# Softmax denominators summed and inverted over all partitions by way of DMA, scaling on GpSimd, residual rows recomputed instead of stored

## The chip, the cores and the metric

One core of a Trainium2 chip. The time is device time of one execution in microseconds (us). Lines such as L546 are lines of the kernel before.

## What is computed

A transformer block on x of 16 sequences by 512 tokens by 256 channels, in float32:

```
x  = input;  xn = layernorm(x)
out = x + attention(xn) + expert_ffn(xn)

attention(xn): h = layernorm(xn) * g + b
  c_q = h @ w_down_q.T;  c_kv = h @ w_down_kv.T        # 128 latent channels each
  q, k, v = up-projections, 16 heads of 64; q, k rotated by position (RoPE)
  attn = softmax(q k^T / 8);  out = concat(attn @ v) @ w_out.T + xn
expert_ffn(xn): scores = layernorm(xn)*g + b @ centroids.T   # 8 experts
  each expert takes its 1024 best tokens of those left, in turn (exact top-k)
  h = layernorm(routed) -> w1 -> gelu -> w2; result + xn, back in token order
```

## The kernel before

**Three stages**, one after the other, each with its own block per engine: SP issues most DMAs, PE multiplies, ACT, DVE and GpSimd (POOL) do the rest. Order on an engine is the written order, and engines meet at semaphores.

**First stage** (`layer_norm_stage`, L36): four groups of four sequences. DVE takes statistics of x, GpSimd computes from them per token a factor and two base numbers (`rows`), and for each token two rows are made: `zb[..., 0:D]`, the twice normalised row (DVE, L147), and `zb[..., D:2D]`, the base row x + 2*xn, that is x times one number plus another (ACT, L204). Both go to `rows_scratch` in DRAM (L103). The load of the next group's x waits for both. PE and ACT make the routing scores of the experts along with it.

**Attention stage** (`attention_stage`, L252): 16 sequences, each with 8 pairs of heads, so 128 pairs, numbered g. PE's part of pair p is written out at L637 to L663: the maxima matmuls of the next pair (L546, four times, into `mb`, at_maxima), the projections of k and q of the pair after next (`project`, into `xb`, at_mixed), the scores of this pair (L564, L565, into a ring of two), the products with V (L575, into `po`, at_out) and the denominators (L587). Each maxima matmul waits until DVE has reduced the one before it (L933). The rotation of k and q (DVE L940, an exchange of odd and even rows by DMA L417 and L418, a sum on GpSimd L1050 and L1056) is followed by a split into a rounded part (ACT L727, L730) and a rest (DVE L924 and L929, GpSimd L1043), and SP moves the parts to their places (`stack`, L431, L432). In the same loop DVE works through the experts' top-k by bits, one step a pair: `route_ask` (L825 to L828) and `route_take` (L835 to L837), in seven rounds of two sequences; in the last two sequences GpSimd writes the order to DRAM (L1063).

**Softmax denominators before.** PE sums the exponentials by a matmul with ones into `xb`, in four groups of 32 partitions (two heads by two halves of the keys). DVE turns them by a transpose of 32x32 blocks (`den_rows`, L948), PE merges the halves by a matmul with a constant (`den_merged`, L594), DVE takes the reciprocals (L952), transposes back (L954) and scales at_out into `oT` (`normalise`, L961). All of this for pair p-1 stands in pair p, for the last pair of a sequence behind it. At the sequence's end PE multiplies the eight `oT` by `wo` (`out_pair`, L615) into `mb`, DVE adds the base row (`zr`, loaded from the scratch at L463) at L1006, and SP stores it.

`xb` is one bank used in a fixed order by projections, denominators, merge and routing sums; each use waits for the read of the one before (`x_read`). The order of a pair on DVE:

```
                    route_first(i, xs, last_two, PAIRS * odd + p)
...
                        den_rows(xs, g - 1, p - 1)
...
                    red(0)
                    turn("k")
                    red(1)
                    turn("q")
...
                        reciprocals(xs, g - 1, p - 1)
                        normalise(b, last, g - 1, p - 1)
                    red(2)
```

**Third stage** (`ffn_stage`): the experts, with rows gathered and scattered by the order. It isn't touched.

Of the kernel before, what the change touches and what calls it, by code (L numbers as in the profile page):

```python
# [35 lines left out]
def layer_norm_stage(nc, t, a, B):  # L36
# [8 lines left out]
    with ExitStack() as c:  # L45
# [13 lines left out]
        zb = sb("ln_zb", [P, GB, TQ, 2 * D])  # L59
# [28 lines left out]
        def _(sp):  # L88
# [25 lines left out]
        def _(dve):  # L114
# [25 lines left out]
            def body(i, last_group):  # L140
                if last_group:
                    round_weights()
                dve.wait_ge(sem["rows_ready"], i + 1)
                for k in range(GB):
                    dve.wait_ge(sem[f"stored{k}"], 16 * i + 16)
                    for q in range(TQ):
                        last = nc.vector.tensor_scalar(zb[:, k, q, 0:D], x[:, k, q], mv[:, k, q, 0:1],  # L147
# [49 lines left out]
        def _(act):  # L197
            with act.Fori(0, B // GB) as i:
                act.wait_ge(sem["rows_ready"], i + 1)
                for j in range(GB + 1):  # L200
                    if j < GB:
                        act.wait_ge(sem[f"stored{j}"], 16 * i + 16)
                        for q in range(TQ):
                            last = nc.scalar.activation(zb[:, j, q, D:2 * D], x[:, j, q], ACT.Identity,  # L204
                                                        bias=rows[:, 2, j, q:q + 1], scale=rows[:, 1, j, q:q + 1])
                        last.then_inc(sem["base_ready"], 1)
                    if j:
                        k = j - 1
                        act.wait_ge(sem["zt_full"], GB * i + k + 1)
                        act.wait_ge(sem["score_full"], GB * i + k + 1)  # L210
                        for kd in range(KD):
                            last = nc.scalar.activation(normT[:, k % 2, kd], ps_z[:, k % 2, kd], ACT.Identity,
                                                        bias=t["ffn_b"][:, kd:kd + 1], scale=t["ffn_g"][:, kd:kd + 1])
                        last.then_inc(sem["norm_ready"], 1)
# [37 lines left out]
def attention_stage(nc, t, a, B):  # L252
# [18 lines left out]
    with ExitStack() as c:  # L271
# [31 lines left out]
        w = sb("rt_work", [P, 10, NT])  # L303
# [28 lines left out]
        rec_step = sem("rec_step")  # L332
        h32_ready, hhi_ready, hlo_ready = sem("h32_ready"), sem("hhi_ready"), sem("hlo_ready")
        c32_ready, chi_ready, clo_ready = sem("c32_ready"), sem("chi_ready"), sem("clo_ready")
        z_loaded, res_loaded, res_stored, reload = sem("z_loaded"), sem("res_loaded"), sem("res_stored"), sem("reload")
        rt_step, rt_count, rt_list, rt_rows, rt_scattered = [
# [5 lines left out]
        PV0, O0, OUT0, STORED0 = 2, 1, 1, 16  # L342
# [16 lines left out]
        def x_order(kind):  # L359

            order = []
            for p in range(PAIRS):
                ahead = p + 2 < PAIRS or kind != "odd_last"
                order += [("k", p + 2), ("q", p + 2)] if ahead else []
                order += [("sum", p - 1)] if p else []
# [3 lines left out]
            return order + [("sum", PAIRS - 1)]  # L369
# [35 lines left out]
        def _(sp):  # L405
# [34 lines left out]

            def body(i, odd, last_two):
                b, last = 2 * i + odd, last_two and odd == 1
                xs = x_uses(i, odd, last_two)
                for p in range(PAIRS):
# [4 lines left out]
                    if not last or p + 1 < PAIRS:  # L449
                        stack(g + 1, p + 1, 1)  # L450
                    if not last or p + 2 < PAIRS:
                        for what in ("k", "q"):
                            cross(x_at(xs, (what, p + 2)), what, g + 2)
# [5 lines left out]
                    if p == 5:  # L459
# [3 lines left out]
                        sp.dma_start(zr[:], t["rows_by_seq"][b][:, :, D:2 * D]).then_inc(res_loaded, 16)  # L463
# [16 lines left out]
        def _(pe):  # L480
# [110 lines left out]
            def den_merged(xs, p):  # L591

# [925 lines left out]
```

## Time and profile before

| | |
|---|---|
| median of 3 runs | 3257.4 us (3252.59 to 3260.29) |
| profiled execution | 3254.7 us, its span 3252.8 us |
| busy: PE / DVE / ACT / GpSimd | 2807.8 / 2105.6 / 1174.9 / 871.4 us |
| share of the span | 86% / 65% / 36% / 27% |
| mean granted TensorE clock | 0.914 |
| DMA, mean over the span | 72 GB/s |
| first, attention, third stage | about 140, 2633 and 479 us |

Busy time is time in an instruction; an engine that waits at a semaphore isn't busy. Each group of instructions also has the idle time of its engine ahead of it and the instruction whose end closed it. A granted clock of 1.00 is 2.4 GHz, of 0.50 1.2 GHz, and a stretch's number is a mean over it.

### The profile page before, as it was taken

Reading aid. Unit: us, or ns where it says so; the run is one execution under the profiler, and the core shown is the slowest. Engines: PE = TensorE matmul, PEld = TensorE weight load, DVE = VectorE, ACT = ScalarE, POOL = GpSimd, SP = SyncE. Lnnn points to the kernel's source line nnn. Section 1 sums busy time; section 2 is a strip of 40 time slices with the busy share of each in tenths; the row PEclk is TensorE's granted clock in tenths of the full one; section 3 lists DMA queues with packets and bytes.
Section 4 is the critical chain, followed back from the end, with each engine's and each line's share of the span. In section 5 each row is a group of like instructions: output and inputs, shape, how many; then the busy total and the mean of one; then the engine's idle time right before and its main releaser. Section 6 shows DMA issues by size and latency. Waiting matters only on the chain. (4 is left out here: it accounts for less than half of the span.)

```text
span 3252.8 us, 43436 instructions
## 1 busy us (share of the span) xinstructions
PE 2807.8 (86%) x12978; PEld 1713.7 (53%) x12978; DVE 2105.6 (65%) x3174; ACT 1174.9 (36%) x1575; POOL 871.4 (27%) x657
## 2 busy tenths in 40 slices
PE   3579988998889888988898889888988887599998
PEld 1244545554545455545454545454545453388887
DVE  4468675867586758675867586758675545256665
ACT  3434343434343434343434343434343322133332
POOL 2122221212121212121213121312132433234433
PEclk8779999999999999999999999999999888799999
DMA  6322221222122212222222222222223322232431
GB/s 221 141 65 69 59 69 56 68 59 67 57 69 59 66 57 69 59 66 58 68 59 66 60 66 60 65 60 66 62 62 59 55 50 49 60 117 92 126 114 39
DMA packets 161957, 234.92 MB, mean 72 GB/s; under 512 B 34096, under 2 KB 79152, under 8 KB 161712
## 3 DMA queue, kind: packets, MB, share of 16 engines
q1 hardware_dynamic: 151344, 206.80, 22.2%
q0 software_dynamic: 10368, 25.21, 2.4%
q8 instruction: 110, 1.80, 0.2%
q14 instruction: 135, 1.11, 0.1%
HBM read 63.59 MB, written 33.59 MB: 30 GB/s over the span
## 5 line engine op out<-in xcount | busy, mean ns | idle before, releaser
L737 ACT ACTIVATE at_probs<-at_ring 128x1024 f32<-128x1024 f32 x512 | 525.4, 1026 | 777.9 <-PE at_ring L565 777.8
L933 DVE TENSOR_REDUCE at_mx<-at_maxima 128x2 f32<-128x1024 f32 x512 | 624.0, 1219 | 166.0 <-PE at_maxima L546 161.7
L575 PE MATMUL at_out<-at_probs,at_V 128*64 128x512 f32 x2048 | 624.9, 742 | 0.8 <-DVE at_oT L961 0.8
L546 PE MATMUL at_maxima<-at_kA,at_qC 128*128 128x512 f32 x1024 | 374.5, 449 | 210.7 <-DVE at_mx L933 171.7
L1056 POOL TENSOR_TENSOR at_kr<-at_rot,at_crossed 128x512 f32<-128x512 f32 x128 | 164.2, 1283 | 1308.1 <-DMA at_crossed<-at_rot 1308.1
L564 PE MATMUL at_ring<-at_qC,at_kA 128*128 128x512 f32 x1024 | 437.6, 427 | 27.1 <-issue 27.1
L565 PE MATMUL at_ring<-at_qD,at_kB 65*128 65x512 f32 x1024 | 423.6, 414 | 0.0
L546 PEld LDWEIGHTS at_maxima<-at_kA,at_qC 128*128 128x128 f32 x1024 | 181.0, 200 | 365.9 <-DVE at_mx L933 204.2
L575 PEld LDWEIGHTS at_out<-at_probs,at_V 128*64 128x64 f32 x2048 | 153.3, 166 | 396.4 <-issue 388.2
L940 DVE TENSOR_TENSOR at_rot<-at_mixed,at_turns 128x1024 f32<-128x1024 f32 x256 | 313.5, 1225 | 56.8 <-PE at_mixed L487 42.7
L924 DVE TENSOR_TENSOR at_kA<-at_kr,at_kA 64x512 fp32r<-64x512 f32 x256 | 204.8, 800 | 195.3 <-ACT at_kA L730 187.8
L727 ACT CAST at_qC<-at_qr 64x512 fp32r<-64x512 f32 x256 | 157.7, 616 | 417.3 <-POOL at_qr L1050 414.2
L1050 POOL TENSOR_TENSOR at_qr<-at_rot,at_crossed 128x512 f32<-128x512 f32 x128 | 162.0, 1266 | 346.2 <-DVE at_qD L929 295.3
L587 PE MATMUL at_mixed<-at_probs,ones 128*32 128x512 f32 x2048 | 246.2, 598 | 9.2 <-DVE at_rt_work L857 9.2
L564 PEld LDWEIGHTS at_ring<-at_qC,at_kA 128*128 128x128 f32 x1024 | 207.7, 203 | 77.3 <-issue 32.2
L1043 POOL TENSOR_TENSOR at_qD<-at_qr,at_qC 64x512 fp32r<-64x512 f32 x128 | 212.1, 1657 | 107.7 <-ACT at_kA L730 107.5
L565 PEld LDWEIGHTS at_ring<-at_qD,at_kB 65*128 65x128 f32 x1024 | 207.7, 203 | 43.4
L615 PE MATMUL at_maxima<-at_wo,at_oT 128*128 128x256 f32 x1024 | 228.9, 382 | 0.0
L615 PEld LDWEIGHTS at_maxima<-at_wo,at_oT 128*128 128x128 f32 x1024 | 192.0, 190 | 37.8 <-issue 13.0
L1274 PE MATMUL ff_ps_o<-ff_w,ff_hh 128*128 128x256 f32 x1536 | 201.8, 283 | 9.3 <-DVE ff_hh L1365 9.3
L1274 PEld LDWEIGHTS ff_ps_o<-ff_w,ff_hh 128*128 128x128 f32 x1536 | 197.5, 188 | 20.5 <-DVE ff_hh L1365 12.0
L948 DVE STREAM_TRANSPOSE at_rec<-at_mixed 128x512 f32<-128x512 f32 x128 | 91.8, 717 | 136.9 <-PE at_mixed L587 124.7
(163 smaller groups left out, 3479.4 us busy)
## 6 DMA issues: line engine op xcount, KB each, us to landing
at_crossed<-at_rot SPq DMA_DIRECT2D x512, 128.0 KB, 2.0
at_qC<-at_qC SPq DMA_DIRECT2D x256, 128.0 KB, 2.2
at_kB<-at_kA SPq DMA_DIRECT2D x256, 128.0 KB, 2.4
rows_scratch<-ln_zb SPq DMA_DIRECT2D x16, 1024.0 KB, 8.5
at_zr<-rows_scratch SPq DMA_DIRECT2D x32, 512.0 KB, 3.5
ff_raw<-in_w SPq DMA_DIRECT2D x16, 1024.0 KB, 8.0
ln_x<-in_x SPq DMA_DIRECT2D x16, 512.0 KB, 3.8
rows_scratch<-at_zr SPq DMA_DIRECT2D x16, 512.0 KB, 3.3
```

Source lines behind the costliest of these rows:

```text
L546: last = T.matmul(mb[:, i], qC[:, par, head, q * P:(q + 1) * P], kA[:, par, head], start=True, stop=True)
L564: T.matmul(slot[:, head], kA[:, par, head, keys], qC[:, par, head], start=True, stop=False)
L565: last = T.matmul(slot[:, head], kB[0:DH + 1, par, head, keys], qD[0:DH + 1, par, head], start=False, stop=True)
L575: last = T.matmul(po[head * DH:(head + 1) * DH], V[:, kt, h * DH:(h + 1) * DH], probs[:, p % 2, kt, head], start=(kt == 0), stop=(kt == TQ ...
L587: last = T.matmul(xb[r:r + 32], t["ones"][:, 0:32], probs[:, p % 2, 2 * half + j, head], start=(half == 0), stop=(half == TQ // 2 - 1))
L615: last = T.matmul(mb[:, q // 2, (q % 2) * D:(q % 2 + 1) * D], oT[:, p, q * P:(q + 1) * P], wo[:, p], start=(p == 0 and q % 2 == 0), stop=( ...
L737: A.activation(probs[:, p % 2, kt], ring[ring_local(b, "S", p, kt) % 2][:], ACT.Exp, scale=SCALE).then_inc(ring_read, 1)
L924: V_.tensor_tensor(kA[o, par, head], kr[s], kA[s, par, head].bitcast(F32), ALU.subtract).then_inc(alo_ready, 1)
L933: V_.tensor_reduce(mx[:, 2 * j:2 * j + 2], mb[:], AX.X, ALU.max, negate=True).then_inc(m_read, 1)
L940: V_.tensor_tensor(rot[:, 0 if what == "q" else 1], xb[:].unsqueeze(1).broadcast_to([P, 2, S]), turns[:], ALU.mult).then_inc(x_read, 1)
L1043: G.tensor_tensor(qD[0:DH, p % 2, 0], qr[0:DH], qC[0:DH, p % 2, 0].bitcast(F32), ALU.subtract).then_inc(qlo_ready, 1)
L1274: last = T.matmul(acc(q), xx, ww, start=(f == 0 and m == 0 and q % 2 == 0), stop=(f == NF - 1 and m == 2), skip_group_check=True)
```

## The change

**First stage.** `zb` holds the normalised row alone, so SP stores half as many bytes and the loads of x wait for DVE's scaling alone. ACT's 64 base activations are gone. Instead DVE copies the two base numbers of a group into `base_rows` (128x32). In the attention stage SP loads x itself into `zr` in pair 5, and ACT makes the base row there in pair 6 by four activations of 128x256 (`residual`).

**Denominators.** After PE's denominators and last product ACT copies `xb` to `den` (128x512) and `po` to `oT` (128x512). SP spreads the four rows of sums over all partitions with four DMAs of 16 bytes a partition (`gather_sums`), DVE adds the halves and takes the reciprocals of 128x8 (`reciprocals`), SP writes them to a scratch in DRAM as two rows (`rows_of_reciprocals`) and reads each row back to 64 partitions (`spread_reciprocals`, 256 KB into `rec`), and GpSimd multiplies `oT` by `rec` in place (`normalise`). The transposes, the merge matmul and its constant are gone. Smaller buffers of the routing are renumbered.

```diff
@@ first stage, SP @@
                     sp.wait_ge(sem["z_ready"], GB * i + k + 1)
                     sp.sem_inc(sem["passed"], 1)
-                    sp.wait_ge(sem["base_ready"], GB * i + k + 1)
-                    sp.sem_inc(sem["passed"], 1)
...
-                    sp.dma_start(t["rows_by_seq"][GB * i + k], zb[:, k]).then_inc(sem[f"stored{k}"], 16)
+                    sp.dma_start(t["rows_by_seq"][GB * i + k][:, :, 0:D], zb[:, k]).then_inc(sem[f"stored{k}"], 16)
@@ attention stage, SP @@
+            def gather_sums(xs, g, p):
+
+                sp.wait_ge(rec_ready, g + REC0)
+                sp.sem_inc(reload, 1)
+                sp.wait_ge(x_read, x_at(xs, ("den", p)) + 1)
+                sp.sem_inc(reload, 1)
+                for r in range(4):
+                    sp.dma_start(den_col[:, r], den[32 * r:32 * r + 1].rearrange("o (p c) -> o p c", c=QC)).then_inc(den_gathered, 16)
+
+            def rows_of_reciprocals(g):
+
+                sp.wait_ge(rec_loaded, 16 * g + 16 * REC0)
+                sp.sem_inc(reload, 1)
+                sp.wait_ge(rec_ready, g + 1 + REC0)
+                sp.sem_inc(reload, 1)
+                sp.dma_start(t["rec_rows"].rearrange("h (p c) -> p h c", c=QC), rec_col[:]).then_inc(rec_row, 16)
+
+            def spread_reciprocals(g):
+
+                sp.wait_ge(o_done, g + O0)
+                sp.sem_inc(reload, 1)
+                sp.wait_ge(rec_row, 16 * (g + 1) + 16 * REC0)
+                sp.sem_inc(reload, 1)
+                sp.dma_start(rec[:], t["rec_rows"].unsqueeze(1).broadcast_to([2, DH, S])).then_inc(rec_loaded, 16)
...
+                g = PAIRS * b + PAIRS - 1
+                gather_sums(xs, g, PAIRS - 1)
+                rows_of_reciprocals(g)
+                spread_reciprocals(g)
@@ attention stage, PE @@
             def times_v(b, g, p, kt):
                 if kt == 0:
-                    pe.wait_ge(o_done, g + O0)
+                    pe.wait_ge(o_copied, g + O0)
@@ attention stage, ACT @@
+            def sums_copied(xs, g, p):
+                act.wait_ge(x_full, x_at(xs, ("den", p)) + 1)
+                act.wait_ge(den_gathered, 64 * g + 64 * REC0)
+                A.copy(den[:], xb[:]).then_inc(x_read, 1)
+
+            def out_copied(b, g, p):
+                act.wait_ge(pv_full, g + 1 + PV0)
+                if p == 0:
+                    act.wait_ge(out_full, b + OUT0)
+                A.copy(oT[:, p], po[:]).then_inc(o_copied, 1)
...
+                    if p == 6:
+                        residual(b)
                     if p == 5 and not last:
                         latent(b + 1, ring_at(b, "c"), x_at(xs, ("q", PAIRS - 1)) + 1)
+                    sums_copied(xs, g, p)
+                    out_copied(b, g, p)
@@ attention stage, DVE @@
+            def reciprocals(g):
+                dve.wait_ge(den_gathered, 64 * (g + 1) + 64 * REC0)
+                V_.tensor_tensor(den_sum[:], den_col[:, 0::2], den_col[:, 1::2], ALU.add).then_inc(den_summed, 1)
+                dve.wait_ge(den_summed, g + 1)
+                dve.wait_ge(rec_row, 16 * g + 16 * REC0)
+                V_.reciprocal(rec_col[:], den_sum[:]).then_inc(rec_ready, 1)
@@ attention stage, GpSimd @@
+            def normalise(g, p):
+                pool.wait_ge(rec_loaded, 16 * (g + 1) + 16 * REC0)
+                pool.wait_ge(o_copied, g + 1 + O0)
+                G.tensor_tensor(oT[:, p], oT[:, p], rec[:], ALU.mult).then_inc(o_done, 1)
...
                         sum_k(g + 2)
                         sum_q(g + 2)
+                    if p:
+                        normalise(g - 1, p - 1)
```

The order on SP's queue, in pair 1 of a sequence; before:

```order
L431 DMA at_qC<-at_qC 64x512
L432 DMA at_kB<-at_kA 64x512
L438 DMA at_qD<-at_mrows 1x8x128
...
L431 DMA at_qC<-at_qC 64x512
L432 DMA at_kB<-at_kA 64x512
...
L417 DMA at_crossed<-at_rot 64x512
L418 DMA at_crossed<-at_rot 64x512
...
L417 DMA at_crossed<-at_rot 64x512
L418 DMA at_crossed<-at_rot 64x512
```

and now:

```order
L429 DMA at_qC<-at_qC 64x512
L430 DMA at_kB<-at_kA 64x512
L443 REGISTER_ALU
L446 DMA at_den_col<-at_den 128x1x4 x4
...
L415 DMA at_crossed<-at_rot 64x512
L416 DMA at_crossed<-at_rot 64x512
L450 ISA
L454 DMA rec_scratch<-at_rec_col 128x2x4
...
L415 DMA at_crossed<-at_rot 64x512
L416 DMA at_crossed<-at_rot 64x512
...
L462 DMA at_rec<-rec_scratch 128x1x512
```

The first at_crossed pair is that of k, the second that of q. Four gathers stand now ahead of k's crossing, the write of the reciprocals between k's and q's, and the spread behind q's; each with its wait, and the next pair's at_qC and at_kB behind all of them.

On DVE, the same pair, from the rotation of q to the third reduction; before:

```order
L940 TENSOR_TENSOR at_rot<-at_mixed,at_turns 128x1024
L951 REGISTER_ALU
L952 RECIPROCAL at_rec_col<-at_mixed 128x16
L954 STREAM_TRANSPOSE at_rec<-at_rec_col 128x512
L961 TENSOR_TENSOR at_oT<-at_out,at_rec 128x512
L932 REGISTER_ALU
L933 TENSOR_REDUCE at_mx<-at_maxima 128x2
```

and now:

```order
L987 TENSOR_TENSOR at_rot<-at_mixed,at_turns 128x1024
L991 ISA
L992 TENSOR_TENSOR at_den_sum<-at_den_col 128x8
L994 ISA
L995 RECIPROCAL at_rec_col<-at_den_sum 128x8
L979 REGISTER_ALU
L980 TENSOR_REDUCE at_mx<-at_maxima 128x2
```

Three instructions, two of them over 512 columns, have become two over eight. The transpose ahead of the pair's kA subtraction (L948) is gone too.

On ACT, the end of a pair, behind the last exponential; now, where before the row of at_kA was the last:

```order
L743 CAST at_mrows<-at_maxima 8x128
L752 CAST at_qC<-at_qr 64x512
L755 CAST at_kA<-at_kr 64x512
L772 REGISTER_ALU
L773 ISA
L774 COPY at_den<-at_mixed 128x512
L780 COPY at_oT<-at_out 128x512
```

Two copies of 128x512 have come in ahead of the next pair's first exponential; the first of them frees at_mixed for PE's next projection.

## Rows read from the trace of the kernel before

**Rows 1.** Busy us by engine (instructions), granted clock, DMA share, GB/s; attention stage
```profile
140.00:2773.00 2633.00, 2315.96 (x10117) 1311.17 (x10117) 1776.11 (x2590) 977.31 (x1287) 672.82 (x472) 0.91 0.22 62
```

**Rows 2.** Groups by line: count | busy us, mean ns | idle before, releasers
```profile
L546 PE MATMUL at_maxima<-at_kA,at_qC 128*128 128x512 f32 x1024 | 374.5, 449 | 210.7 <-DVE at_mx L933 171.7 <-DMA at_qC<-at_qC 38.9
...
L485 PE MATMUL at_mixed<-at_cl,at_wk 128*128 128x512 f32 x128 | 57.5, 449 | 61.0 <-POOL at_cl L1038 23.6 <-DVE at_rec L948 22.9 <-issue 12.6
```

**Rows 3.** Time order, pair 2 of sequence 5: start, us, engine, line [idle before]
```profile
1043.96 0.40 PE L594 MATMUL at_mixed<-at_rec,merge 128*128 128x16 f32 x2
...
1046.04 1.21 DVE L933 TENSOR_REDUCE at_mx<-at_maxima 128x2 f32<-128x1024 f32 x1
...
1047.30 0.73 PE L546 MATMUL at_maxima<-at_kA,at_qC 128*128 128x512 f32 x2 [1.80 <-DVE at_mx L933]
```

**Rows 4.** Two pairs' stretches: columns as in rows 1
```profile
1005.20:1020.40 15.20, 13.89 (x68) 7.44 (x67) 12.57 (x18) 7.02 (x10) 4.32 (x3) 1.00 0.42 118
...
1056.20:1073.90 17.70, 15.90 (x70) 8.01 (x70) 14.51 (x26) 6.63 (x9) 4.31 (x3) 0.90 0.24 65
```

**Rows 5.** Time order, pairs 1 to 3 of sequence 5: DVE, SP's queue, GpSimd
```profile
1038.05 0.69 DVE L924 TENSOR_TENSOR at_kA<-at_kr,at_kA 64x512 fp32r<-64x512 f32 x1
...
1041.67 0.48 SPq L417 DMA_DIRECT2D at_crossed<-at_rot  x1
...
1044.37 1.29 POOL L1056 TENSOR_TENSOR at_kr<-at_rot,at_crossed 128x512 f32<-128x512 f32 x1 [10.51 <-DMA at_crossed<-at_rot]
...
1048.21 1.27 POOL L1050 TENSOR_TENSOR at_qr<-at_rot,at_crossed 128x512 f32<-128x512 f32 x1 [2.55 <-DVE at_qD L929]
...
1050.68 0.69 DVE L924 TENSOR_TENSOR at_kA<-at_kr,at_kA 64x512 fp32r<-64x512 f32 x1 [1.38 <-ACT at_kA L730]
...
1053.40 0.62 DVE L828 TENSOR_REDUCE at_rt_cnt<-at_rt_ge 128x7 f32<-128x448 f32 x1
...
1054.58 0.72 DVE L948 STREAM_TRANSPOSE at_rec<-at_mixed 128x512 f32<-128x512 f32 x1 [0.56 <-PE at_mixed L587]
...
1055.33 0.69 DVE L924 TENSOR_TENSOR at_kA<-at_kr,at_kA 64x512 fp32r<-64x512 f32 x1
...
1059.95 1.22 DVE L940 TENSOR_TENSOR at_rot<-at_mixed,at_turns 128x1024 f32<-128x1024 f32 x1
```

**Rows 6.** Time order, pair 5 to 6 of sequence 5: GpSimd beside DVE
```profile
1107.03 2.35 POOL L1038 TENSOR_TENSOR at_cl<-at_h,at_cl 128x1024 fp32r<-128x1024 f32 x1 [5.96 <-ACT at_cl L711]
...
1107.42 2.51 DVE L924 TENSOR_TENSOR at_kA<-at_kr,at_kA 64x512 fp32r<-64x512 f32 x1
```

**Rows 7.** Time order, pair 4 of sequence 5: ACT, two halves of 128x512
```profile
1087.40 1.45 ACT L694 ACTIVATE at_h<-at_ring,at_gb 128x512 f32<-128x512 f32 x2
```

**Rows 8.** Time order, end of sequence 4: PE
```profile
981.72 1.92 PE L587 MATMUL at_mixed<-at_probs,ones 128*32 128x512 f32 x16
...
990.01 8.88 PE L615 MATMUL at_maxima<-at_wo,at_oT 128*128 128x256 f32 x40
```

**Rows 9.** Time order, first stage and start of the second
```profile
56.35 0.28 POOL L194 TENSOR_SCALAR ln_rows<-ln_tmp 128x16 f32<-128x16 f32 x1 [0.20 <-POOL ln_tmp L186]
...
56.99 3.32 DVE L147 TENSOR_SCALAR ln_zb<-ln_x,ln_mv,ln_rows 128x256 f32<-128x256 f32 x10 [0.44 <-POOL ln_rows L194]
...
60.37 8.90 SPq L90 DMA_DIRECT2D ln_x<-in_x  x4
...
75.88 0.26 POOL L178 TENSOR_SCALAR ln_tmp<-ln_mv 128x16 f32<-128x16 f32 x1 [19.25 <-DVE ln_mv L125]
...
133.84 0.19 DVE L161 COPY scores<-ln_ps_t 128x32 f32<-128x32 f32 x1 [0.47 <-PE ln_ps_t L247]
...
140.10 0.39 SPq L407 DMA_DIRECT2D at_zr<-rows_scratch  x1
```

**Rows 10.** DMA issues: count, KB each, median us from issue to landing
```profile
at_crossed<-at_rot SPq DMA_DIRECT2D x512, 128.0 KB, 2.0
...
at_zr<-rows_scratch SPq DMA_DIRECT2D x32, 512.0 KB, 3.5
```

More of the change, by code:

```diff
@@ L198, in _ @@
             with act.Fori(0, B // GB) as i:
[L199 to L214, printed above, removed]
+                for k in range(GB):
+                    act.wait_ge(sem["zt_full"], GB * i + k + 1)
+                    act.wait_ge(sem["score_full"], GB * i + k + 1)
+                    for kd in range(KD):
+                        last = nc.scalar.activation(normT[:, k % 2, kd], ps_z[:, k % 2, kd], ACT.Identity,
+                                                    bias=t["ffn_b"][:, kd:kd + 1], scale=t["ffn_g"][:, kd:kd + 1])
+                    last.then_inc(sem["norm_ready"], 1)
         @block.tensor
@@ L293, in attention_stage @@
         mx = sb("mx", [P, MROWS])
+        base = sb("base", [P, 2, TQ])
         mrows = sb("mrows", [MROWS, P], R)
         probs = sb("probs", [P, 2, TQ, 2, S])
-        rec_col = sb("rec_col", [P, S // 32])
+        QC = S // P
+        den = sb("den", [P, S])
+        den_col = sb("den_col", [P, 4, QC])
+        den_sum = sb("den_sum", [P, 2, QC])
+        rec_col = sb("rec_col", [P, 2, QC])
         rec = sb("rec", [P, S])
@@ L368, in x_order @@
                 order += [("den", p)]
-            return order + [("sum", PAIRS - 1)]
+            return order
         ROUNDS = len(SHIFTS)
@@ L450, in body @@
                         stack(g + 1, p + 1, 1)
+                    if p:
+                        gather_sums(xs, g - 1, p - 1)
                     if not last or p + 2 < PAIRS:
-                        for what in ("k", "q"):
-                            cross(x_at(xs, (what, p + 2)), what, g + 2)
+                        cross(x_at(xs, ("k", p + 2)), "k", g + 2)
+                    if p:
+                        rows_of_reciprocals(g - 1)
+                    if not last or p + 2 < PAIRS:
+                        cross(x_at(xs, ("q", p + 2)), "q", g + 2)
+                    if p:
+                        spread_reciprocals(g - 1)
                     if p == 0:
@@ L589, in denominators @@
                 last.then_inc(x_full, 1)
-            def den_merged(xs, p):
-                pe.wait_ge(x_read, x_at(xs, ("sum", p)))
-                T.matmul(xb[:, 0:S // 32], t["merge"][:], rec[:, ::32], start=True, stop=True).then_inc(x_full, 1)
             def total(xs, e, p):
@@ L607, in earlier @@
                 pe.wait_ge(rt_list, 2 * e + (1 if xs[1] == "even_last" else j + 1))
-                T.matmul(xb[:, 0:NT], t["before"][:], w[:, 8 + j], start=True, stop=True)
-                T.matmul(xb[:, NT:2 * NT], t["ones"][:], w[:, 8 + j], start=True, stop=True).then_inc(x_full, 1)
+                T.matmul(xb[:, 0:NT], t["before"][:], w[:, 5 + j], start=True, stop=True)
+                T.matmul(xb[:, NT:2 * NT], t["ones"][:], w[:, 5 + j], start=True, stop=True).then_inc(x_full, 1)
             def out_pair(b, p):
@@ L730, in rounded, with residual @@
                 A.copy(kA[s, par, head], kr[s]).then_inc(hi_ready, 1)
+            def residual(b):
+                act.wait_ge(base_taken, b + 1)
+                act.wait_ge(res_loaded, 16 * b + 16)
+                for q in range(TQ):
+                    last = A.activation(zr[:, q], zr[:, q], ACT.Identity, bias=base[:, 1, q:q + 1], scale=base[:, 0, q:q + 1])
+                last.then_inc(base_ready, 1)
             def exps(b, g, p, kt):
@@ L988, in body @@
                     if p:
-                        reciprocals(xs, g - 1, p - 1)
-                        normalise(b, last, g - 1, p - 1)
+                        reciprocals(g - 1)
                     red(2)
@@ L1411, in build @@
             "ones": sb("ones", [P, P]),
-            "merge": sb("merge", [P, P]),
             "ffn_g": sb("ffn_g", [P, KD]),
```

102 lines of the change are left out of this document (44 added, 58 removed).

## The prediction

> **What bounds the kernel now.** I read the busy share by stage first, then the groups of instructions with the idle time before them, then one pair of heads in time order, and last the stretches in which the added work will stand.
>
> The attention stage is 2633 of 3252.8 us, and PE is busy in 2316 of them [rows 1]. So the first question is what PE waits for. The largest wait ends at the matmuls that write at_maxima (L546): 171.7 us behind DVE's reduction of the same tile [rows 2]. Rows 3 show one such wait whole. Between the second rotation and the third reduction DVE runs the reciprocal, a transpose and the scaling of the head outputs; the third reduction therefore ends at 1047.25, and the fourth pair of maxima matmuls starts at 1047.30, after 1.80 us of idle PE [rows 3]. At 1.80 us each, 171.7 us are about 95 such waits in 128 pairs. A second wait is the first projection of a pair behind DVE's transpose of the denominators: 22.9 us [rows 2].
>
> The clock is part of it. A pair without the 1.80 us wait took 15.2 us at a granted clock of 1.00; a later one with it took 17.7 us at 0.90, a mix of the 2.4 and 1.2 GHz levels [rows 4].
>
> **What the change takes off the path.** The three DVE steps between rotation and third reduction become an addition and a reciprocal of 128x8, so nearly all of the 171.7 us can go. The merge matmul leaves PE: L594 stands for 0.40 us in the row but overlaps its neighbours, I take 0.24 us of PE time, 128 times 31 us [rows 3]. The transpose ahead of the projection goes to ACT: 22.9 us. Where GpSimd computes the low part of at_cl, DVE's kA subtraction took 2.51 us, because it started 0.39 us after GpSimd's 2.35 us [rows 6], against 0.69 us elsewhere [rows 5]. DVE now comes there 0.72 us earlier (the transpose L948 is gone [rows 5]), ahead of GpSimd; in the 15 sequences with this step I count 1 us each, 15 us. Gross: 171.7 + 31 + 22.9 + 15 = 241 us.
>
> **What the change puts in its place.** The q crossing is now queued on SP behind the write of the reciprocals, and this write behind DVE's reciprocal. That closes a loop through four engines, and I price it from rows 5:
> - DVE, from the kA subtraction of head 0 (1050.68) to the end of the routing steps (1053.40 + 0.62): 3.34 us;
> - DVE, from the kA subtraction of head 1 (1055.33) over two reductions and two rotations (1059.95 + 1.22): 5.84 us, of which about 0.2 is a wait for PE: 5.65;
> - the new addition and reciprocal: the old reciprocal of 128x16 took 0.26 us, so two small ones with a hand-over 0.3 to 0.6; I take 0.45;
> - SP's hand-over and the issue of the reciprocals' write: a crossing takes 0.48 to issue, with the hand-over 0.68;
> - first q crossing issued to GpSimd's sum: by the k crossing, 1041.67 to 1044.37, 2.70 us;
> - GpSimd's sum of q to DVE's next kA subtraction: 1048.21 to 1050.68, 2.47 us.
>
> Sum 15.3 us. Into it comes GpSimd's new multiplication. By the row of the same shape (128x512, L1050) it takes 1.27 us [rows 5], and it starts when the spread reciprocals land: write 2.0 to 3.5 us, then spread 2.0 to 3.5 us, by the nearest transfers [rows 10], of which the second is issued behind the q crossings. That is within a microsecond of the moment when DVE wants its kA subtraction, and rows 6 show that the two don't run together. So the loop gains between 0 (it is over) and 2.0 us (DVE waits for all of it and for GpSimd's next subtraction). I take 1.1: 16.4 us, range 15.3 to 17.3.
>
> The Trainium skill (SBUF — State Buffer, on its two separate sides) says that the port pair which GpSimd shares with a DVE operation on two SBUF inputs is locked for the whole instruction and the other fully blocks. By this rule, which rows 6 bear out, a collision costs up to 1.27 us; a shared bandwidth would cost less. Its page DMA: Bandwidth & Descriptors (anatomy of one DMA) puts about 2.0 us of fixed cost on each transfer, the receipt from HBM heaviest, which speaks against a round trip to DRAM here; by its fit the spread of 256 KB would take an estimated 2.6 us, inside my bounds.
>
> A normal pair takes 17.28 us now, from head 1's kA subtraction at 1038.05 to the next at 1055.33 [rows 5]. Without wait and merge PE would need 17.28 - 1.80 - 0.24 = 15.24. In pairs with a routing step the loop of 16.4 decides instead and gives back 1.16 us. These are pairs 1 to 4, 6 and 7 of even and 1 to 4 of odd sequences, ten in each of seven rounds: 70 x 1.16 = 81 us. Pairs without routing have a loop 3.3 us shorter, hidden behind PE; pair 5 is held by the latents.
>
> ACT gets two copies of 128x512 per pair (0.72 us each by L694 [rows 7]). They lie beside PE's denominators and last product, so normally nothing. In pair 4 they stand behind the normalisation (1.45 us and a rounding), in pair 6 behind four residual activations, and PE's next projection waits for the first copy: I take 0.6 and 0.4 us, 15 + 16 times, 15 us. If all ACT cover were gone it would be 0.72 x 128 = 92 us.
>
> At a sequence's end the last pair is on the path in any case. Denominators end at 983.64; PE has other output products until the last eight of the group that ends at 998.89, that is 1.78 us earlier, at 997.1, or 996.9 without merge [rows 8]: 13.2 us of cover. The chain: copy 0.72, four gathers 2.1 to issue and 2.0 to land, addition and reciprocal 0.45, issue 0.68, write 2.0 to 3.5, spread 2.0 to 3.5, multiplication 1.27: 11.2 to 14.2 us. I charge 0.5 us, 16 times 8 us. In the last two sequences GpSimd's scattered writes slow all transfers; three more in the chain may cost 0.7 us in each of 14 pairs, 10 us (an estimate).
>
> Attention: 241 - 81 - 15 - 8 - 10 = 127 us gained.
>
> **First stage.** A group takes 28.7 us. From rows ready (56.35 + 0.28 = 56.63) to the start of the next statistics chain on GpSimd (75.88) there are 19.25 us, since the loads of x wait for ACT's base rows too: issued from 60.37 to 69.27 [rows 9]. Now they wait for DVE's scaling alone: 0.36 us to begin, ten scalings 3.32 us, so four of them 1.33 each sequence, last load at about 6 us. With the 6.6 us that now lie between the last load's issue (69.27) and GpSimd's start (75.88), GpSimd starts 12.6 to 13.1 us after the rows are ready, not 19.25. That is 6 us in each of three cycles; DVE's score copies may then decide, so I take 17.4. At the end DVE is done at 134.03, but the next stage starts its load at 140.10, behind the last stores [rows 9]; these are now half as long and earlier: 4.5 of the 6 us. Together 22 us, range 12 to 24.
>
> **Sum.** 127 + 22 = 149 us off the profiled execution's 3254.7 us (its span is 3252.8): 3106 us. The median of the runs is 3257.4, 0.1% above, within the 0.2% that a measurement of this kernel can tell from no change.
>
> **Rivals.**
> A, the loop is short and the clock stays up: the multiplication misses DVE (loop 15.3) and PE, with no wait of 1.80 us, keeps more of the high clock, as in the first row of rows 4. For it: that row. Against it: PE still waits about 1 us in two places for a loop of 15.3. The give-back of 81 shrinks to 4, 3029 us.
> B, collisions: GpSimd's multiplication and its next subtraction both get ahead of DVE. Loop 17.3, give-back 70 x 2.06 = 144 instead of 81: 3169 us. For it: the landing falls in that microsecond; against it: DVE's subtraction is asked for at the same time as GpSimd's in rows 5 and came first.
> C, slower: DVE's addition waits for the gathered denominators and so holds the third reduction. SP issues the gathers behind head 1's transfers, about when DVE starts head 1's subtraction (1055.33); issue 2.1 and landing 2.0 give 1059.4 against 1061.17, when DVE wants them. It decides from about 5 us of landing instead of 2.0. At 6 us the loop is 18.8, the give-back 70 x 3.56 = 249, 3274 us. Against it: no small transfer between SBUF tiles takes that long here [rows 10]; four in a row with 16 bytes a partition are not in the trace.
> D, the wait moves at PE instead of going: the projection waits 1.3 us in each pair for ACT's copy. 112 pairs of this, 146 us, cancel the gain: about 3252 us. Against it: ACT ends its casts in rows like rows 5 before PE's denominators do.
>
> **How the numbers follow.** Forecast 0.46, A 0.18, B 0.21, C 0.10, D 0.05. The range 3020 to 3200 takes in A and B and leaves out C, D and some of the edges. Faster by over 0.2%: forecast, A, B and a little of D, 0.86; within 0.2% 0.04; slower 0.10.
>
> **What would show it.** The 171.7 us at L546 behind DVE falls, to a wait under 1.2 us per pair, and part of it reappears before the second maxima matmuls. Pairs with routing take about 16.4 us from reduction to reduction. DVE's wait for the gathered denominators is near zero outside a sequence's last pair. DVE's kA subtraction is often longer than 0.69 us, beside GpSimd's multiplication. The first zr load comes near 118 us instead of 140.10. The prediction is wrong if q's crossing lands much more than 1.1 us later behind rotation than now, if PE waits for ACT's copy in every pair, or if the output products of a sequence wait several microseconds.

## The result: 5.5% slower, where 4.6% faster was forecast

The changed kernel takes 3439.5 us (median of 4 runs, 3420.64 to 3442.87), the kernel before, beside it, 3258.76: ratio 1.0547, 95% interval 1.0506 to 1.0588. The profiled execution took 3442.87 us, with a span of 3441.1. It lies outside the range and on the side to which 0.10 was given.

**Where the time went.** The stages of the changed kernel by engine (columns as in [rows 1]):

```profile
120.71:3013.30 2892.59, 2307.75 (x10034) 1381.07 (x10034) 1505.25 (x2365) 1148.51 (x1616) 800.81 (x608) 0.89 0.25 68
3013.30:3441.00 427.70, 382.24 (x2432) 344.55 (x2432) 250.87 (x337) 130.19 (x179) 160.01 (x132) 0.96 0.33 102
```

The same two stretches before, cut at the DVE step ahead of the last store (2825.30) as they are above:

```profile
140.10:2825.30 2685.20, 2356.33 (x10290) 1337.18 (x10290) 1787.56 (x2605) 985.76 (x1296) 681.15 (x480) 0.91 0.22 60
2825.30:3252.80 427.50, 382.47 (x2432) 344.69 (x2432) 251.24 (x337) 130.23 (x179) 158.92 (x132) 0.96 0.33 102
```

The first stage gained 140.10 - 120.71 = 19.4 us, the attention stage lost 2892.6 - 2685.2 = 207.4, the third is the same. DVE is busy 282 us less in the attention stage, and none of it reaches the end: PE is busy 49 us less there and waits 256 us longer.

The groups of the changed kernel that answer to [rows 2], and those of the new work:

```profile
L580 PE MATMUL at_maxima<-at_kA,at_qC 128*128 128x512 f32 x1024 | 390.9, 466 | 420.8 <-DMA at_qC<-at_qC 348.7 <-DVE at_mx L980 71.9
L644 PE MATMUL at_maxima<-at_wo,at_oT 128*128 128x256 f32 x1024 | 256.8, 413 | 93.3 <-POOL at_oT L1093 86.6 <-ACT at_mrows L743 6.7
...
L519 PE MATMUL at_mixed<-at_cl,at_wk 128*128 128x512 f32 x128 | 65.6, 512 | 20.1 <-issue 12.8 <-POOL at_cl L1070 4.6 <-ACT at_den L774 1.4
...
L992 DVE TENSOR_TENSOR at_den_sum<-at_den_col 128x8 f32<-128x8 f32 x128 | 40.3, 315 | 111.6 <-DMA at_den_col<-at_den 111.6
...
L1093 POOL TENSOR_TENSOR at_oT<-at_oT,at_rec 128x512 f32<-128x512 f32 x128 | 167.3, 1307 | 815.5 <-DMA at_rec<-rec_scratch 791.5 <-ACT at_oT L780 24.0
```

At the maxima matmuls the wait behind DVE fell from 171.7 to 71.9 us. But that behind the transfer of at_qC rose from 38.9 to 348.7, and a PE that already waits for at_qC has less left to wait for DVE (e1 below tells the two apart). The output products of a sequence (L644), which waited for nothing before, wait 86.6 us for GpSimd's multiplication.

One pair of the changed kernel in time order (SP's queue, GpSimd, PE) shows both at once; before, the same stretch looked like [rows 3, 5]:

```profile
1075.54 1.23 DVE L987 TENSOR_TENSOR at_rot<-at_mixed,at_turns 128x1024 f32<-128x1024 f32 x1 [1.66 <-PE at_mixed L521]
...
1077.28 0.38 SPq L454 DMA_DIRECT2D rec_scratch<-at_rec_col  x1
1077.93 0.48 SPq L415 DMA_DIRECT2D at_crossed<-at_rot  x1
...
1079.30 0.59 SPq L462 DMA_DIRECT2D at_rec<-rec_scratch  x1
...
1083.15 0.50 SPq L429 DMA_DIRECT2D at_qC<-at_qC  x1
...
1084.25 0.16 DVE L884 TENSOR_TENSOR at_rt_cur<-at_rt_cur,at_rt_step 128x1 int32<-128x1 int32 x1
1084.44 0.17 DVE L872 TENSOR_TENSOR at_rt_cand<-cand_bits,at_rt_cur 128x7 int32<-128x7 int32 x1
...
1086.65 1.34 POOL L1093 TENSOR_TENSOR at_oT<-at_oT,at_rec 128x512 f32<-128x512 f32 x1 [4.77 <-DMA at_rec<-rec_scratch]
...
1087.23 0.73 PE L580 MATMUL at_maxima<-at_kA,at_qC 128*128 128x512 f32 x2 [2.33 <-DMA at_qC<-at_qC]
```

The spread of the reciprocals is issued at 1079.30 and used at 1086.65, 7.35 us later. at_qC is issued 3.85 us behind it and is used 0.58 us after the spread is: it lands at about the same time. What the DMA engines do meanwhile, in 40 slices of 0.25 us from 1078 to 1088 (busy tenths of the 16 engines, then GB/s):

```profile
DMA  2300761920011111111111111887984111597984
GB/s 6 11 0 0 270 254 57 377 90 0 16 41 49 49 49 49 66 49 49 49 49 49 49 49 66 221 205 189 254 205 115 49 53 49 150 231 172 246 188 107
```

From 1080.75 on one eighth of the 16 engines' time is used, at 49 GB/s; a crossing or at_qC before and behind it runs at 200 GB/s and more. One eighth of 16 engines is two engines. In the records of the packets the spread's are 128 of 2048 bytes at 84 ns each, 24 per us: 24 x 0.084 = 2.0 are under way at a time, and 128 / 24 = 5.3 us. The records don't name the engine of a packet. By the Trainium skill (DMA: Bandwidth & Descriptors, why a DMA increments its semaphore by 16 and not by 1) a transfer uses as many engines as the largest number up to 16 that divides the slowest dimension of both its patterns. The spread's source pattern is [2, 64, 512], so 2; the rate agrees. I had used this page in the prediction for its fixed cost, and had not put the shape of the new transfer to this rule.

The issues of the changed kernel (count, KB, median us to landing), answering to [rows 10]; before, at_qC landed after 2.2 and at_kB after 2.4 us:

```profile
at_qC<-at_qC SPq DMA_DIRECT2D x256, 128.0 KB, 3.5
at_kB<-at_kA SPq DMA_DIRECT2D x256, 128.0 KB, 3.5
...
at_den_col<-at_den SPq DMA_DIRECT2D x512, 2.0 KB, 2.1
at_zr<-in_x SPq DMA_DIRECT2D x16, 512.0 KB, 9.2
```

The end of a sequence of the changed kernel, answering to [rows 8]; the chain from ACT's copy to the last products:

```profile
1011.42 0.58 ACT L774 COPY at_den<-at_mixed 128x512 f32<-128x512 f32 x1
...
1012.10 2.46 SPq L446 DMA_DIRECT2D at_den_col<-at_den  x4
1016.08 0.17 DVE L992 TENSOR_TENSOR at_den_sum<-at_den_col 128x8 f32<-128x8 f32 x1 [4.64 <-DMA at_den_col<-at_den]
1016.38 0.20 DVE L995 RECIPROCAL at_rec_col<-at_den_sum 128x8 f32<-128x8 f32 x1
1016.67 0.36 SPq L454 DMA_DIRECT2D rec_scratch<-at_rec_col  x1
1018.70 0.56 SPq L462 DMA_DIRECT2D at_rec<-rec_scratch  x1
1026.15 1.26 POOL L1093 TENSOR_TENSOR at_oT<-at_oT,at_rec 128x512 f32<-128x512 f32 x1 [13.13 <-DMA at_rec<-rec_scratch]
1027.47 3.66 PE L644 MATMUL at_maxima<-at_wo,at_oT 128*128 128x256 f32 x8 [3.69 <-POOL at_oT L1093]
```

From 1011.42 to 1027.41 it is 16.0 us. 7.45 of them are the spread, with nothing else on the queues.

### The profile page after: what moved, and what is told of

Read it like the earlier page. It is cut to its first block and busy times, and to the rows that moved or that the text cites. A ratio compares the mean times of both kernels' runs of the same rounds, so it can differ in the third digit from the quotient of the medians.

```text
span 3441.1 us, 45024 instructions
## 1 busy us (share of the span) xinstructions
PE 2754.3 (80%) x12722; PEld 1757.5 (51%) x12722; DVE 1823.0 (53%) x2938; ACT 1307.0 (38%) x1831; POOL 992.9 (29%) x785
## 5 line engine op out<-in xcount | busy, mean ns | idle before, releaser
L580 PE MATMUL at_maxima<-at_kA,at_qC 128*128 128x512 f32 x1024 | 390.9, 466 | 420.8 <-DMA at_qC<-at_qC 348.7
L609 PE MATMUL at_out<-at_probs,at_V 128*64 128x512 f32 x2048 | 500.7, 610 | 0.0
L599 PE MATMUL at_ring<-at_qD,at_kB 65*128 65x512 f32 x1024 | 446.6, 436 | 0.0
L971 DVE TENSOR_TENSOR at_kA<-at_kr,at_kA 64x512 fp32r<-64x512 f32 x256 | 182.0, 711 | 451.9 <-ACT at_kA L755 416.4
L1093 POOL TENSOR_TENSOR at_oT<-at_oT,at_rec 128x512 f32<-128x512 f32 x128 | 167.3, 1307 | 815.5 <-DMA at_rec<-rec_scratch 791.5
L644 PE MATMUL at_maxima<-at_wo,at_oT 128*128 128x256 f32 x1024 | 256.8, 413 | 93.3 <-POOL at_oT L1093 86.6
L609 PEld LDWEIGHTS at_out<-at_probs,at_V 128*64 128x64 f32 x2048 | 125.2, 137 | 306.4 <-issue 296.9
L644 PEld LDWEIGHTS at_maxima<-at_wo,at_oT 128*128 128x128 f32 x1024 | 208.1, 206 | 144.1 <-POOL at_oT L1093 93.4
L598 PEld LDWEIGHTS at_ring<-at_qC,at_kA 128*128 128x128 f32 x1024 | 225.9, 221 | 72.8 <-issue 14.5
L790 ACT COPY at_V<-at_ring 128x1024 f32<-128x1024 f32 x64 | 64.9, 1015 | 341.1 <-PE at_ring L521 341.1
```

What stands on the lines that cost most here:

```text
L580: last = T.matmul(mb[:, i], qC[:, par, head, q * P:(q + 1) * P], kA[:, par, head], start=True, stop=True)
L598: T.matmul(slot[:, head], kA[:, par, head, keys], qC[:, par, head], start=True, stop=False)
L599: last = T.matmul(slot[:, head], kB[0:DH + 1, par, head, keys], qD[0:DH + 1, par, head], start=False, stop=True)
L609: last = T.matmul(po[head * DH:(head + 1) * DH], V[:, kt, h * DH:(h + 1) * DH], probs[:, p % 2, kt, head], start=(kt == 0), stop=(kt == TQ ...
L644: last = T.matmul(mb[:, q // 2, (q % 2) * D:(q % 2 + 1) * D], oT[:, p, q * P:(q + 1) * P], wo[:, p], start=(p == 0 and q % 2 == 0), stop=( ...
L971: V_.tensor_tensor(kA[o, par, head], kr[s], kA[s, par, head].bitcast(F32), ALU.subtract).then_inc(alo_ready, 1)
```

## Experiments

Ratios are to the kernel before, run beside each on the same chip; its time differed a little from chip to chip (3251.73 to 3268.71 us), so differences between experiments go by the ratios, if not said otherwise. "Pairs 2 and 3" are median periods from reduction to reduction of these two pairs of a sequence over the profile (before: 17.3 and 17.7 us, changed kernel 18.4 and 18.2).

**e1_spread_by_head: the spread as two transfers.**

```diff
-                sp.dma_start(rec[:], t["rec_rows"].unsqueeze(1).broadcast_to([2, DH, S])).then_inc(rec_loaded, 16)
+                for h in range(2):
+                    sp.dma_start(rec[h * DH:(h + 1) * DH], t["rec_rows"][h].unsqueeze(0).broadcast_to([DH, S])).then_inc(rec_loaded, 16)
```

> The changed kernel, with the spread of the reciprocals as two transfers of 64x512, one for each head, instead of one of 2x64x512. Bytes, source and place in SP's queue stay. Theory 1 (two engines): in the changed kernel the packets of this transfer run at 24 per us, each 84 ns long, which is two of the 16 engines for 5.3 us, since its outer dimension is 2; the next pair's at_qC stands behind it on those two and lands after 3.5 us instead of 2.2. With an outer dimension of 64 it spreads over all engines: GpSimd's multiplication starts about 3 us after the spread's issue instead of 7.4, at_qC lands in about 2.2 to 2.5 us, and the kernel takes 3080 to 3180 us. Theory 2 (length of the chain: four gathers with 2.46 us of SP's queue, two trips to DRAM and SP's waits for them): the time stays above 3350 us. Theory 3 (reading the same two rows of DRAM 64 times is slow on whatever engines): the spread still lands after 7 us and the time stays above 3400 us.

Measured 3242.05 us (10 runs, 3214.98 to 3265.47), ratio 0.9917 (0.9889 to 0.9945), 197 us less than the changed kernel by the times and 205 by the ratios, for the same bytes and one issue more. That is 62 us above the range that was expected of theory 1, and over 100 below theories 2 and 3. The same two views of it, the DMA engines from 1024 to 1034 and the issues:

```profile
DMA  0019100046676300000018969710009889911101
GB/s 8 8 74 393 58 0 0 0 57 172 180 270 221 123 25 0 0 0 0 0 33 205 229 180 213 172 33 0 0 0 221 172 205 205 205 42 4 3 3 4
...
at_qC<-at_qC SPq DMA_DIRECT2D x256, 128.0 KB, 2.2
...
at_rec<-rec_scratch SPq DMA_DIRECT2D x256, 128.0 KB, 3.0
```

The 256 KB that took 5.3 us on two engines pass in 1.75 us (seven slices from 1026.0). Each half of the spread lands in 3.0 us, within the 2.0 to 3.5 that the prediction took, GpSimd's multiplication starts 3.6 us after the first issue (median; 7.65 in the changed kernel), and at_qC is back at 2.2. So one shape of one transfer was worth 197 us. But 3242 isn't 3106: a second step was off too. With the first stage's 21 us (e3) taken out, the new denominators are worth nothing yet. PE's wait behind DVE is back as well:

```profile
L581 PE MATMUL at_maxima<-at_kA,at_qC 128*128 128x512 f32 x1024 | 376.6, 451 | 290.7 <-DVE at_mx L981 185.3 <-DMA at_qC<-at_qC 103.2 <-ACT at_probs L770 1.9
```

Of the 185.3 us 101 end at the fourth maxima matmuls of a pair (169 before) and 83 at the second (2 before).

**e2_spread_8_columns: only 8 of the 512 columns are spread**, the rest of `rec` is set to ones once, so the scaling is left out for them.

```diff
-                sp.dma_start(rec[:], t["rec_rows"].unsqueeze(1).broadcast_to([2, DH, S])).then_inc(rec_loaded, 16)
+                sp.dma_start(rec[:, 0:8], t["rec_rows"][:, 0:8].unsqueeze(1).broadcast_to([2, DH, 8])).then_inc(rec_loaded, 16)
...
+            V_.memset(rec[:], 1.0)
```

> The changed kernel, with the spread reduced to the first 8 of 512 columns (32 bytes a partition), in the same form 2x64x8, with the same waits; the rest of the reciprocals' tile holds ones, so the outputs are scaled with ones in most columns. It takes away the occupation of the engines and leaves the chain. Theory 1: as the kernel with two spreads or 10 to 40 us faster, 3060 to 3160 us. Theory 2: above 3350 us.

Measured 3176.56 us, ratio 0.9716 (0.97 to 0.9733), 17 us above the expected range. The same two-row shape does no harm when its packets are small (at_qC lands in 2.2 us), so it isn't the shape alone, it is how long its packets take. Against e1 some 65 us go with the bytes (DVE's kA subtractions, too, take 194 us in all against 234); another 71 to the forecast of 3106 don't, since even a spread that is all but empty leaves 3177.

**e3_first_stage_alone: the changed first stage and `residual`, with the old denominators.**

> The kernel before with the first stage's part of the change alone: half rows stored, base numbers kept, x loaded again and the base row made by ACT in pair 6; the denominators as before. By the changed kernel's trace, where the attention stage's first load starts 19.4 us earlier, 3232 to 3242 us under all theories of the spread. If the residual on ACT or the load of x costs something in the attention stage, 3245 us or more; if it costs over 1.2 us per sequence, no gain is left.

Measured 3245.7 us, ratio 0.9936 (0.992 to 0.9953): 21 us gained. The first-stage term was 22. The time itself is above the 3232 to 3242 expected, but so was the kernel before beside it, 3268.71 us.

**f1_write_behind_q: e1, and on SP the write of the reciprocals goes behind q's crossing.**

```diff
-                    if p:
-                        rows_of_reciprocals(g - 1)
                     if not last or p + 2 < PAIRS:
                         cross(x_at(xs, ("q", p + 2)), "q", g + 2)
                     if p:
+                        rows_of_reciprocals(g - 1)
                         spread_reciprocals(g - 1)
```

> The kernel with the spread by head (3242 us), with SP's write of the reciprocals moved behind q's crossing. There q's crossing was issued 1.15 us after DVE's second rotation (1021.03 to 1022.18), of which 0.41 us were DVE's addition and reciprocal. Theory 1 (a loop over DVE, SP and GpSimd, from which this takes about 0.9 us): 0.9 us for each of the 70 to 100 pairs that it holds, 3150 to 3190 us. Theory 2 (the collisions of GpSimd's multiplication with DVE's routing steps hold the loop, and a later spread makes them neither fewer nor shorter): within 20 us of 3242 us, or slower.

Measured 3098.4 us, ratio 0.9534 (0.9511 to 0.9558). From 0.9917 that is 3.8 points, 125 us, for the order of two entries in one queue, and more than either theory expected; why it is more was not tried. Pairs 2 and 3 fall from 18.1 and 18.2 us to 15.5 and 17.1, the wait of PE behind DVE's reduction from 185.3 to 139.6.

**f2_multiply_a_pair_later: e1, and GpSimd's multiplication of a pair stands one pair later, between the sums of k and q.** There it seldom meets DVE's kA subtractions: 14 of the 128 multiplications overlap one, against 104 in e1.

```diff
+                    if p >= 2:
+                        normalise(g - 2, p - 2)
+                    if ahead:
                         sum_q(g + 2)
-                    if p:
-                        normalise(g - 1, p - 1)
...
-                normalise(PAIRS * b + PAIRS - 1, PAIRS - 1)
+                for p in (PAIRS - 2, PAIRS - 1):
+                    normalise(PAIRS * b + p, p)
```

> The kernel with the spread by head, with GpSimd's multiplication one pair later, between its sums of k and of q, where DVE works from PSUM. It takes nothing from SP's queue. In the profile of the spread by head, DVE's way from head 0's to head 1's kA subtraction takes 4.6 to 5.3 us beside two operations of GpSimd, where 3.4 us were expected. Theory 2 (collisions): 1.2 us less for each of 70 to 100 pairs, 3120 to 3165 us. Theory 1 (the write ahead of q's crossing): 3210 us or more, since the crossing stays as late; GpSimd's sum of q can even come later.

Measured 3164.83 us, ratio 0.973 (0.9706 to 0.9754), 61 us below e1. The two kernels' rows of DVE's kA subtraction, e1 first, show what the collisions cost:

```profile
L972 DVE TENSOR_TENSOR at_kA<-at_kr,at_kA 64x512 fp32r<-64x512 f32 x256 | 234.0, 914 | 412.2 <-ACT at_kA L756 376.9 <-DVE at_rt_cnt L876 18.5 <-issue 11.7
```

```profile
L972 DVE TENSOR_TENSOR at_kA<-at_kr,at_kA 64x512 fp32r<-64x512 f32 x256 | 179.2, 700 | 393.0 <-ACT at_kA L756 356.9 <-DVE at_rt_cnt L876 18.5 <-issue 12.6
```

Its mean falls from 914 to 700 ns, 55 us over the kernel. The collisions aren't all of the 61 us: the wait of the output products behind GpSimd falls too, from 39.9 to 18.4 us, most of it at the end of the last sequence.

**f3_both: f1 and f2 together.**

> Both edits, the write behind q's crossing and the multiplication a pair later, on the spread by head. If both parts of the loop count, it gets so short (about 14.3 us) that PE decides at 14 to 15.5 us a pair: 3040 to 3120 us. If only one of them counts, it is as the better of the two.

Measured 3070.07 us (3062.69 to 3078.1), ratio 0.9451 (0.9422 to 0.9479). This is the version that beats both kernels, by 5.5% and, by the two ratios, 10.4%. Pairs 1 to 3 take 15.2, 15.0 and 16.2 us. Its groups:

```profile
L580 PE MATMUL at_maxima<-at_kA,at_qC 128*128 128x512 f32 x1024 | 364.4, 438 | 181.7 <-DVE at_mx L980 108.3 <-DMA at_qC<-at_qC 70.9 <-ACT at_probs L769 1.0
...
L644 PE MATMUL at_maxima<-at_wo,at_oT 128*128 128x256 f32 x1024 | 231.2, 387 | 15.2 <-POOL at_oT L1093 15.2
```

The mean granted clock is 0.950, against 0.914 before and 0.901 in the changed kernel, so PE's own matmuls are shorter too (438 ns here for the maxima, 466 in the changed kernel, 449 in [rows 2]).

**f4_both_one_spread: f3 with the first spread of 2x64x512 put back.**

> The same two edits, but the spread as in the changed kernel, one transfer with outer dimension 2. Theory of the two engines: the spread still stands on two engines ahead of the next pair's at_qC, PE waits for at_qC, and the kernel is 100 us or more behind the one with both edits and the spread by head. Rival: the 5.3 us only hurt by way of GpSimd, which waits for them with its multiplication; then a pair's slack hides them and this kernel is within 30 us of the other.

Measured 3530.63 us, ratio 1.088 (1.0836 to 1.0924), 460 us above f3. The spread now stands 2.3 us ahead of the next pair's first at_qC instead of 3.8, so more of its 5.3 us falls on at_qC: the first is used 6.7 us after its issue (4.5 in the changed kernel; medians where PE waits for it), and the pair's second, issued 4.9 us behind the spread, lands in 5.2 us. A better order elsewhere made the bad transfer dearer.

**g1_act_one_spread: f4 with this one transfer on ACT's queue.** It tells whether at_qC waits because it stands behind the spread in SP's queue, or because two engines are busy.

```diff
@@ ACT, behind the fourth exponential @@
+                act.dma_start(rec[:], t["rec_rows"].unsqueeze(1).broadcast_to([2, DH, S])).then_inc(rec_loaded, 16)
```

> f4_both_one_spread (3530.6 us) with its one transfer of 2x64x512 moved from SP's queue to ACT's, behind the fourth exponential of the next pair; all else as in f4. Theory 1, the order of a queue: at_qC stands behind the long spread in SP's queue and can't land before it, so on a queue of its own the spread no longer holds at_qC, whose landing goes back from about 3.5 to 2.2 us, and the time falls towards the 3070 us of f3_both: 3070 to 3200. Theory 2, the two busy DMA engines: the spread's packets keep two engines busy for some 5 us, and every transfer of 64 or 128 rows that also uses these two waits for them whatever queue it is from; at_qC stays at 3 us and more, and the time stays above 3350. Theory 3, the late landing alone: at_rec lands 7 us after its issue, GpSimd's multiplication then collides with DVE; at_qC lands in 2.2 us, and the time is in between, 3200 to 3350.

Measured 3486.25 us, ratio 1.0699 (1.0679 to 1.0719), 1.8 points below f4; the landing of a pair's second at_qC stays at 5.2 us. In time order, a spread on ACT's queue and at_qC on SP's:

```profile
1060.68 0.51 ACTq L767 DMA_DIRECT2D at_rec<-rec_scratch  x1
1063.00 0.48 SPq L430 DMA_DIRECT2D at_qC<-at_qC  x1
...
1069.29 1.12 PE L570 MATMUL at_maxima<-at_kA,at_qC 128*128 128x512 f32 x2 [4.19 <-DMA at_qC<-at_qC]
```

6.29 us from the issue of at_qC to its use, from a queue that holds no spread (median 6.1, against 6.7 in f4). So it isn't SP's order that holds at_qC, and the time falls in theory 2's range. That it is at_qC's own packets on the two busy engines that wait is the reading that fits; the records, without an engine to each packet, don't show it directly. The Trainium skill (Trainium Kernel Development and Optimization, key constraints) says that DMAs issued from SP, ACT and POOL run on the same 16 engines, and that another queue saves the issue time alone; that the late landing stayed agrees with the first.

**g2_act_two_spreads: f3 with its two spreads on ACT's queue.**

> f3_both (3070.1 us) with its two spreads by head on ACT's queue instead of SP's. SP then issues two transfers less in each pair. If SP's queue and its issue times (0.5 to 0.6 us a transfer) take part in the loop over DVE, SP and GpSimd: 3040 to 3065. If not, or if ACT's two issues of about 0.6 us lie in the way of its copies: 3065 to 3095.

Measured 3130.88 us, ratio 0.9592 (0.9575 to 0.9609), slower than f3 (0.9451) and above both ranges. So taking SP's two issues out gains nothing that outweighs their cost on ACT. In the profile ACT's rounding of q (L742) has 64.2 us of idle time put down to "issue", and in f3 next to none: ACT's two issues stand ahead of work that others wait for. That this is the whole of the 1.4% wasn't tried.

## Why the prediction was wrong, step by step

- **The wait behind DVE goes.** The merge matmul and the projection's wait behind DVE's transpose are gone. The 171.7 us fell to 71.9 in the changed kernel, but in part because PE waited for at_qC instead: in e1, where at_qC lands as before, they are 185.3. Over half is left where it was, at the fourth maxima matmuls, and the rest has come in at the second, where the prediction looked for a part of it. It took the loop's 81 us off the gain for that place, which was too little (below).
- **The spread lands in 2.0 to 3.5 us, "by the nearest transfers".** This is the step that failed, and it decides the sign. The nearest rows were transfers of 64 and 128 rows; the spread has an outer dimension of 2, its packets went two at a time, and it took 7.4 us, also against the 2.6 that the prediction estimated from its bytes. e1 changes nothing but this: 197 us.
- **at_qC lands as before behind it.** Not named at all. None of the rivals had PE wait for at_qC; it is PE's largest wait in the changed kernel, 348.7 us.
- **The loop of 16.4 us.** Closed where the prediction put it, but too short. e1, where the spread lands as assumed, has it undisturbed by the transfer. From the stretch below its terms are: kA subtraction of head 0 to the end of the routing steps 4.40 (taken 3.34); subtraction of head 1 to the end of rotation 5.51 (5.65); addition and reciprocal 0.41 (0.45); to q's crossing 0.74 (0.68); crossing to GpSimd's sum 3.36 (2.70); sum to the next subtraction 2.47 (2.47); with 0.23 between, 17.12 us, and pairs 2 and 3 have a median of 18.1 and 18.2. Over the 63 routing pairs that don't end a sequence the mean of e1 is 17.8 us: an estimated (17.8 - 16.4) x 70 pairs = 98 us more than forecast. With 26 us more in the last two sequences (below) 3106 becomes 3230, against e1's 3242. Rival B named a loop of this kind, with 17.3 us.

```profile
1010.89 0.69 DVE L972 TENSOR_TENSOR at_kA<-at_kr,at_kA 64x512 fp32r<-64x512 f32 x1 [2.64 <-ACT at_kA L756]
...
1011.16 1.57 POOL L1094 TENSOR_TENSOR at_oT<-at_oT,at_rec 128x512 f32<-128x512 f32 x1 [1.47 <-DMA at_rec<-rec_scratch]
...
1012.06 0.68 DVE L885 TENSOR_TENSOR at_rt_cur<-at_rt_cur,at_rt_step 128x1 int32<-128x1 int32 x1
...
1012.68 1.27 POOL L1076 TENSOR_TENSOR at_qD<-at_qr,at_qC 64x512 fp32r<-64x512 f32 x1
1012.77 1.20 DVE L873 TENSOR_TENSOR at_rt_cand<-cand_bits,at_rt_cur 128x7 int32<-128x7 int32 x1
...
1014.67 0.62 DVE L876 TENSOR_REDUCE at_rt_cnt<-at_rt_ge 128x7 f32<-128x448 f32 x1
...
1015.52 0.69 DVE L972 TENSOR_TENSOR at_kA<-at_kr,at_kA 64x512 fp32r<-64x512 f32 x1 [0.24 <-DVE at_rt_cnt L876]
...
1017.40 0.74 PE L581 MATMUL at_maxima<-at_kA,at_qC 128*128 128x512 f32 x2 [1.85 <-DVE at_mx L981]
...
1019.81 1.22 DVE L988 TENSOR_TENSOR at_rot<-at_mixed,at_turns 128x1024 f32<-128x1024 f32 x1
...
1022.18 0.47 SPq L415 DMA_DIRECT2D at_crossed<-at_rot  x1
...
1025.54 1.27 POOL L1083 TENSOR_TENSOR at_qr<-at_rot,at_crossed 128x512 f32<-128x512 f32 x1 [2.33 <-DMA at_crossed<-at_rot]
...
1028.01 0.68 DVE L972 TENSOR_TENSOR at_kA<-at_kr,at_kA 64x512 fp32r<-64x512 f32 x1 [3.11 <-ACT at_kA L756]
```

- **The collision costs 1.1 us.** The prediction put it at DVE's kA subtraction; in the pair above that still takes 0.69 us, and the collision falls on a small routing step. The way from head 0's subtraction to the end of the steps takes 4.40 us against the 3.34 read from [rows 5], and 1.03 of the difference is the step on 128x7: 1.20 us beside GpSimd's two operations, 0.17 before. The step on 128x1 is no longer than it was: its 0.68 us were 0.66 in the pair that the 3.34 come from, beside GpSimd's at_qD subtraction. Over the whole of e1 both kinds occur (the kA mean is 914 ns, 800 before). In the changed kernel itself, where the spread landed so late, only 26 of the 128 multiplications met a kA subtraction, against e1's 104. The pair of [rows 5]:

```profile
1050.73 1.76 POOL L1043 TENSOR_TENSOR at_qD<-at_qr,at_qC 64x512 fp32r<-64x512 f32 x1 [1.25 <-ACT at_kA L730]
...
1051.85 0.66 DVE L837 TENSOR_TENSOR at_rt_cur<-at_rt_cur,at_rt_step 128x1 int32<-128x1 int32 x1
...
1052.54 0.17 DVE L825 TENSOR_TENSOR at_rt_cand<-cand_bits,at_rt_cur 128x7 int32<-128x7 int32 x1
```

- **The write of the reciprocals ahead of q's crossing.** The prediction named this and charged its issue, 0.68 us, within the loop. Taking it out gave 125 us (f1), more than 70 times 0.68 would; how much of that is the clock and how much PE's waits outside the routing pairs isn't told apart.
- **The end of a sequence, 8 us.** 86.6 us. The chain took 16.0 us against 11.2 to 14.2 taken; the difference is the spread's 7.45. In e1 39.9 us are left, in f3 15.2.
- **The last two sequences, 10 us.** They take 424 us from first to last reduction, against 362 before, 398 in e1 and 369 in f3: 62 us more in the changed kernel, 36 in e1. That it is the three more transfers in the chain is likely and wasn't tried by itself.
- **ACT's copies, 15 us, and rival D.** 1.4 us of wait in the changed kernel, 23.0 in e1 and 20.0 in f3, where PE waits for less else: 22 or 23 waits, not one in every pair. D is refuted.
- **Rival C, late gathers.** Refuted: the four gathers land in 2.1 us, and the 111.6 us of DVE's wait in the changed kernel fall into 18 waits, nearly all at the ends of sequences (173.9 us in 27 waits in e1).
- **First stage, 22 us.** 19.4 in the profile, 21 in e3. The first load of zr stands at 120.71 us; near 118 was expected.

## What to carry over

A transfer's bytes don't give its time: look at its outermost dimension on both sides, since here one of 2 left seven eighths of the engines' time unused, and the transfers issued shortly behind it landed late, also from another queue. When a change adds transfers, price what is queued behind them and not only who waits for them. A loop over several engines is as long as its collisions and its queue order make it, and the cheapest cure was that order: one write moved behind the transfer that others wait for. And a wait that shrinks behind a larger one isn't gone: take the larger one away and measure it again.

## What the runs showed of the hardware

- One transfer of 2x64x512 floats to 128 partitions: 24 packets of 2048 bytes per us at 84 ns each, 49 GB/s, and 7.4 us from issue to use in the two rows above (median 7.65). The same bytes as two of 64x512: 3.0 us each to land, 3.6 us from the first issue to use.
- A transfer of 64x512 issued 2.3 us behind it is used 6.7 us after its issue on the same queue (f4) and 6.1 on another (g1). One issued 4.9 and 4.6 us behind it lands in 5.2 us instead of 2.2.
- A DVE step on 128x7 elements takes 1.20 us beside a GpSimd operation of 64x512 (e1), and 0.17 without one (before, and the changed kernel).
- The granted clock was 0.901 with 3441 us of span, 0.914 with 3253, 0.930 (e1) with 3252, 0.945 (f1) with 3081, 0.950 (f3) with 3061: higher in the faster kernels, but not by the span alone. What part of the gain is the clock's wasn't separated.
